# A convolution ahead of a quantized feed-forward block: its kernel stored backwards instead of its input reversed

### What is the reference?

```python
mask = (arange(L) < length[:, None])                  # L = 1024
u_m = u * mask[:, None, :]
dtA = (-exp(log_A_real) + 1j * A_imag) * exp(log_dt)[:, None]
K = 2.0 * einsum('hn,hnl->hl', Cs, exp(dtA[:, :, None] * arange(L))).real
y = irfft(rfft(u_m, 2 * L) * rfft(K, 2 * L))[..., :L] # causal convolution
y = (y + u_m * D[:, None]) * mask[:, None, :]
# feed-forward: w[k, n] = (q[k, n] - z[g, n] - 1) * s[g, n], g = k // 128
q = qweight[k // 8, :] >> (k % 8 * 4)[:, None] & 15
gate, up = y2 @ Wg, y2 @ Wu                           # y2: 2048 x 1024, Wg: 1024 x 2752
out = x + ((gate * sigmoid(gate) * up) @ Wd).astype(float16)
```

### What was edited?

The kernel is stored in DRAM backwards (the tables of exponents run backwards, and the padding stands behind it), so that the Toeplitz tile has its partitions in the reversed order. x is then neither reversed nor masked: it is loaded straight into `u_all`, transposed, and written back in place. What comes out of the convolution has its positions backwards within each block of 128; so gate and up need their rows backwards, and SyncE copies their words to DRAM in reversed order of rows during the convolution, with a second column of shifts for the order within a word. x's mask is left out of the input, since only positions behind a sequence's end are affected, which the output's mask clears. The chunks hold 8, 8, 16, 16 and 16 channels instead of 4 times 16; two are ready ahead of the loop. Tile 0's gate and up loads move ahead of the last two groups' Toeplitz loads.

```diff
-NHC = H // HC
+CHUNKS = ((0, 8), (8, 8), (16, 16), (32, 16), (48, 16))
+AHEAD = 2
-    t[:, C_B:C_B + 32] = np.arange(32)
-    t[:, C_A:C_A + 32] = 32 * np.arange(32)
+    t[:, C_B:C_B + 32] = np.arange(32)[::-1]
+    t[:, C_A:C_A + 32] = 32 * np.arange(32)[::-1]
...
-        turn_ps = [bank[0:2], bank[2:4]]
+        turn_ps = bank[0:2]
+        def x_in(g):
+            return u_all[:, g].rearrange("p c r -> p (c r)")
...
         def _(sp):
+            for g in range(3, NG):
+                sp.dma_start(x_in(g), x_rows(g)).then_inc(x_loaded[g], 16)
+            def store_kernels(c):
+                h0, n = CHUNKS[c]
+                sp.wait_ge(k_sb_ready, c + 1)
+                dst = bass.AP(kpad.tensor, h0 * KPAD, [[32, 32], [KPAD, n], [1, 32]])
+                sp.dma_start(dst, k_sb[:, 0:n, :]).then_inc(k_stored, 16)
+                sp.wait_ge(k_stored, 16 * (c + 1))
...
             store_kernels(0)
             load_toeplitz(0)
             load_toeplitz(1)
+            store_kernels(1)
+            def turn_rows(r):
+                for e, q in ((0, gq), (1, uq)):
+                    sp.dma_start(bass.AP(rows_back.tensor, (e * (HID // PACK) + 15 - r) * INTER,
+                                         [[16 * INTER, G], [INTER // 2, 2], [1, INTER // 2]]),
+                                 bass.AP(q.tensor, r * INTER, [[16 * INTER, G], [INTER // 2, 2], [1, INTER // 2]])
+                                 ).then_inc(rows_back_in, 16)
+            for g in range(NG - 2):
+                if g % 4 == 2 and AHEAD + g // 4 < NCH:
+                    store_kernels(AHEAD + g // 4)
+                if g == NG - 4:
+                    sp.wait_ge(rows_back_in, 16 * 32)
+                    load_weights("g", 0)
+                    load_weights("u", 0)
+                load_toeplitz(g + 2)
+                if g < 8:
+                    for r in (2 * g, 2 * g + 1):
+                        turn_rows(r)
...
         def _(pool):
-            for g in range(POOL_G):
-                pool.tensor_tensor(x_rev[:, g % 4, :].rearrange("p (c l) -> p c l", c=KT)[:, :, ::-1],
-                                   x_in[:, g % 4, :].rearrange("p (c l) -> p c l", c=KT),
-                                   mask_row[:].rearrange("p (c l) -> p c l", c=KT), ALU.mult
-                                   ).then_inc(rev_ready, 1)
...
         def _(act):
-            for g in range(6):
-                take_turned(g)
-            functions_right(0)
-            functions_left(0)
-            for g in range(6, NG):
-                take_turned(g)
+            take_turned(0)
+            functions_first(0)
+            take_turned(1)
+            functions_first(1)
+            functions_first(2)
+            for g in range(2, 8):
+                take_turned(g)
+            functions_right(0)
+            functions_left(0)
+            for g in range(8, NG):
+                take_turned(g)
+            functions_right(1)
+            functions_left(1)
...
         def _(dve):
-            mask_input(POOL_G)
-            mask_input(POOL_G + 1)
             take_kernel(0)
-            for g in range(POOL_G + 2, NG):
-                mask_input(g)
-            unpack_rows()
+            arguments(1)
+            reduce_right(1)
+            reduce_left(1)
+            combine(1)
+            take_kernel(1)
+            for g in range(NG):
+                c = AHEAD + g // 4
+                if g % 4 == 0 and c < NCH:
+                    arguments(c)
+                    reduce_right(c)
+                if g % 4 == 1 and c < NCH:
+                    reduce_left(c)
+                    combine(c)
+                if g % 4 == 2 and c < NCH:
+                    take_kernel(c)
+                take_conv(g)
+                if g == 3:
+                    unpack_rows()
+                if g == 5:
+                    take_scales()
...
         def _(pe):
+            for g in range(8):
                 turn(g)
             pe.wait_ge(par_ready, 8)
...
+            for g in range(8, 13):
                 turn(g)
...
             def convolve(hc, q):
-                    if q == 2 and hh == 1 and hc < NHC - 1:
-                        multiply_kernel(hc + 1)
+                    if g == 0 and hh == 2:
+                        multiply_kernel(1)
+                    if q == 2 and hh == 2 and AHEAD + hc < NCH:
+                        multiply_kernel(AHEAD + hc)
+                    if hh == 0:
+                        pe.wait_ge(u_all_ready, 2 * g + 2)
...
-                            toep[:, slot, P * d:P * d + P],
+                            toep[:, slot, P * (KT - 1 - d):P * (KT - d)],
...
-            pe.wait_ge(y_ready, 2 * NG)
+            pe.wait_ge(k_sb_ready, NCH)
```

More of the change, by code:

```diff
@@ L28 @@
 HALF_G = NG // 2
-KPAD = P + L
-POOL_G = 12
+KPAD = L + P
 TRING = 8
@@ L217, in build_program @@
         w["d"][1] = sb("wd1", [P, HID], F32R)
-        par_in, tab_in, len_in, lens_in = sem("par_in"), sem("tab_in"), sem("len_in"), sem("lens_in")
-        x_loaded = [sem(f"x_loaded{i}") for i in range(4)]
-        logs_in, mask_ready, u_all_ready = sem("logs_in"), sem("mask_ready"), sem("u_all_ready")
+        ai_loaded, c_loaded, d_loaded = sem("ai_loaded"), sem("c_loaded"), sem("d_loaded")
+        tab_in, ident_in_sb, lens_in = sem("tab_in"), sem("ident_in_sb"), sem("lens_in")
+        x_loaded = [sem(f"x_loaded{i}") for i in range(NG)]
+        logs_in, u_all_ready = sem("logs_in"), sem("u_all_ready")
         t_loaded = [sem(f"t_loaded{i}") for i in range(TRING)]
@@ L369, in load_weights @@
                 elif t == TAIL:
-                    for e, q in ((0, gq), (1, uq)):
+                    for e in range(2):
                         for g in range(G):
                             sp.dma_start(q_in[slot][:, g, M_TAIL * e:M_TAIL * e + M_TAIL],
-                                         bass.AP(q.tensor, P * t + rows * g,
+                                         bass.AP(rows_back.tensor, e * (HID // PACK) * INTER + P * t + rows * g,
                                                  [[INTER, 16], [0, PACK], [1, M_TAIL]])
@@ L384, in load_weights @@
                              ).then_inc(q_loaded[slot], 16)
+            for g in range(NG - 2):
+                if g % 4 == 2 and AHEAD + g // 4 < NCH:
+                    store_kernels(AHEAD + g // 4)
+                if g == NG - 4:
+                    sp.wait_ge(k_mm, NCH)
+                    sp.wait_ge(z_stored, 32)
+                    sp.wait_ge(rows_back_in, 16 * 32)
[6 more added lines that the diff above has]
+                if g == 5:
+                    sp.wait_ge(z_ready, 1)
+                    for part, n in ((0, P), (1, ROWS - P)):
+                        sp.dma_start(zscr[:, P * part:P * part + n, :].rearrange("m r n -> r m n"),
+                                     z_one[0:n, :, part, :]).then_inc(z_stored, 16)
             def load_x(hf, tt):
@@ L520, in functions_left, with functions_first @@
[L520 to L524, removed]
+            act.wait_ge(ident_in_sb, 16)
+            act.copy(ident16[:], ident[:]).then_inc(ident16_ready, 1)
+            def functions_first(i):
+                act.wait_ge(f_args, i + 1)
+                if i == 0:
+                    act.activation(exp_are[:], are_arg[:], ACT.Exp).then_inc(f_done, 1)
+                elif i == 1:
+                    act.activation(sn[:], arg_s[:], ACT.Sin).then_inc(f_done, 1)
+                else:
+                    act.activation(cs[:], arg_c[:], ACT.Sin).then_inc(f_done, 1)
@@ new lines, in functions_right, with functions_left @@
+            def functions_right(c):
+                n = CHUNKS[c][1]
+                act.wait_ge(f_args, c * 5 + 4)
+                act.activation(e_r[:, 0:n], e_r[:, 0:n], ACT.Exp).then_inc(f_done, 1)
+                act.wait_ge(f_args, c * 5 + 5)
+                act.activation(e_l[:, 0:n], e_l[:, 0:n], ACT.Exp).then_inc(f_done, 1)
+                act.wait_ge(f_args, c * 5 + 6)
+                act.activation(s_r[:, 0:n], s_r[:, 0:n], ACT.Sin).then_inc(f_done, 1)
+            def functions_left(c):
+                n = CHUNKS[c][1]
+                act.wait_ge(f_args, c * 5 + 7)
+                act.activation(p_1[:, 0:n], p_1[:, 0:n], ACT.Sin).then_inc(f_done, 1)
+                act.wait_ge(f_args, c * 5 + 8)
+                act.activation(p_2[:, 0:n], p_2[:, 0:n], ACT.Sin, bias=tab[:, C_NHPI:C_NHPI + 1]).then_inc(f_done, 1)
@@ L538, in _ @@
             functions_left(0)
-            for g in range(6, NG):
+            for g in range(8, NG):
                 take_turned(g)
-            for hc in range(NHC):
-                for q in range(4):
-                    g = hc * 4 + q
-                    if hc < NHC - 1 and q == 0:
-                        functions_right(hc + 1)
-                    if hc < NHC - 1 and q == 1:
-                        functions_left(hc + 1)
+            functions_right(1)
+            functions_left(1)
+            for g in range(NG):
```

(141 more changed lines are left out.)

175 lines of the change are left out of this document (39 added, 136 removed).

### What does the profiler show before the change?

How to read it: one execution, slowest core, us unless ns; L and a number is a source line. 1 busy time by engine, 2 the same in 40 slices (tenths; PEclk the granted TensorE clock), 3 DMA queues, 4 the chain that set the end, 5 groups by cost and what they waited for, 6 DMA issues and landing times.

```text
span 1256.3 us, 15416 instructions
## 1 busy us (share of the span) xinstructions
PE 1171.2 (93%) x5546; PEld 956.1 (76%) x5546; DVE 915.1 (73%) x915; ACT 844.8 (67%) x1383; POOL 237.3 (19%) x133
## 2 busy tenths in 40 slices
PE   2389899999999999999999979999999999999994
PEld 2389899867878878788787767878878878788772
DVE  8975672367777777777777778877777777777777
ACT  2342120388878788787887867777878788788862
POOL 5402110012121121211212374112121121211211
PEclk9689899999999999999999989999999999999996
DMA  5365556373443434434334246465343433434504
GB/s 174 106 241 203 170 204 244 115 187 100 110 109 91 122 99 103 115 93 120 99 104 113 71 108 175 130 202 171 99 118 95 119 100 102 116 93 119 142 9 192
DMA packets 147618, 162.79 MB, mean 130 GB/s; under 512 B 24710, under 2 KB 110918, under 8 KB 147542
## 3 DMA queue, kind: packets, MB, share of 16 engines
q1 hardware_dynamic: 147510, 161.78, 45.1%
q0 software_dynamic: 32, 0.03, 0.0%
HBM read 152.92 MB, written 8.82 MB: 129 GB/s over the span
## 4 chain that ended last, share of the span: by engine, by line
PE 81%; DVE 12%; issue 2%; DMA 2%; SPq 2%; ACT 1%; POOL 0%; DVEq 0%
PE pair L1034 24%; PE pair L1049 24%; PE pair L1065 24%; PE pair L993 8%; DVE acc L862 1%; SPq L379 1%; DVE p L619 1%; DMA x_fin<-in_x_dram 1%; DVE s_r L619 1%; DVE q_in L809 1%; DVE t L615 1%; DMA z_in<-zeros_plus_one 1%; DVE th_l L712 0%; PE pair L977 0%; DVE turns L717 0%
## 5 line engine op out<-in xcount | busy, mean ns | idle before, releaser
L862 DVE SCALAR_TENSOR_TENSOR acc<-pair,s_down,acc 128x1024 f32<-128x1024 f32 x336 | 431.0, 1283 | 216.9 <-PE pair L1065 216.7
L558 ACT ACTIVATE pair<-pair,ratio 128x512 f32<-128x512 f32 x616 | 383.1, 668 | 123.5 <-PE pair L1034 123.5
L577 ACT ACTIVATE pair<-pair,ratio 128x512 f32<-128x512 f32 x588 | 365.4, 661 | 130.8 <-PE pair L1049 130.8
L1034 PE MATMUL pair<-xs,wg 128*128 128x512 f32 x1408 | 391.8, 400 | 7.8 <-issue 5.3
L1049 PE MATMUL pair<-xs,wu 128*128 128x512 f32 x1344 | 372.2, 399 | 1.8 <-DVE sil L846 1.8
L1034 PEld LDWEIGHTS pair<-xs,wg 128*128 128x128 f32 x1408 | 263.4, 189 | 78.1 <-issue 7.4
L1049 PEld LDWEIGHTS pair<-xs,wu 128*128 128x128 f32 x1344 | 249.4, 189 | 69.0 <-issue 11.7
L1065 PE MATMUL pair<-mid_h,wd 128*128 128x512 f32 x704 | 279.6, 401 | 7.2 <-DVE acc L862 4.5
L1065 PE MATMUL pair<-mid_l,wd 128*128 128x512 f32 x672 | 263.9, 393 | 0.0
L469 POOL CAST mid_h<-sil 128x1024 fp32r<-128x1024 f32 (+1 forms) x44 | 45.7, 1039 | 869.5 <-DVE sil L846 851.2
L1065 PEld LDWEIGHTS pair<-mid_h,wd 128*128 128x128 f32 x704 | 133.0, 190 | 44.6 <-DVE acc L862 10.8
(11 more groups left out here) (149 smaller groups left out, 445.7 us busy)
## 6 DMA issues: line engine op xcount, KB each, us to landing
z_in<-zeros_plus_one SPq DMA_DIRECT2D x130, 256.0 KB, 4.6
toep<-kernel_padded SPq DMA_DIRECT2D x64, 512.0 KB, 4.3
q_in<-_L_ffn_gate_qweight_dram SPq DMA_DIRECT2D x336, 64.0 KB, 2.3
q_in<-in_L_ffn_up_qweight_dram SPq DMA_DIRECT2D x336, 64.0 KB, 2.2
q_in<-_L_ffn_down_qweight_dram SPq DMA_DIRECT2D x42, 512.0 KB, 5.7
toep<-in_x_dram SPq DMA_DIRECT2D x16, 512.0 KB, 4.3
x_fin<-in_x_dram SPq DMA_DIRECT2D x12, 512.0 KB, 7.9
out_dram<-x_fin SPq DMA_DIRECT2D x12, 512.0 KB, 6.9
```

Of the source, the lines that this page charges most:

```text
L558: act.activation(gate_ps[:, tb, :], gate_ps[:, tb, :], ACT.Copy, scale=ratio[:, 0, G * t + g:G * t + g + 1]).then_inc(gate_scaled, 1)
L577: act.activation(up_ps[:, tb, :], up_ps[:, tb, :], ACT.Copy, scale=ratio[:, 1, G * t + g:G * t + g + 1]).then_inc(up_scaled, 1)
L862: dve.scalar_tensor_tensor(out=acc[:, hid, :], in0=ps, scalar=scale, in1=acc[:, hid, :], op0=ALU.mult, op1=ALU.add).then_inc(down_taken, 1)
L1034: mm = pe.matmul(gate_ps[:, tb, :], w["g"][tau % 2][:, g, :], xs[:, part, g, 512 * tb:512 * tb + 512], start=g == 0 and part == 0, stop=pa ...
```

### How long did it take before?

| what | value |
|---|---|
| median of 3 executions | 1258.28 us (1256.48 to 1259.15) |
| the profiled execution | 1258.08 us, its span 1256.3 us |
| TensorE (PE) busy | 1171.2 us, 93% of the span |
| VectorE (DVE) busy | 915.1 us, 73% |
| ScalarE (ACT) busy | 844.8 us, 67% |
| GpSimd (POOL) busy | 237.3 us, 19% |
| chain that ended last | PE 81%, DVE 12%, issue 2%, DMA 2% |

### What was expected?

VectorE's chain was taken to bound the kernel until the first convolution matmul at 74.32 us, TensorE after it. Gains of 28.5 + 9.6 - 0.6 = 37.5 us gave 1220.5 us, range 1212 to 1232.

### Did it help?

Change in run time: -2.6%.

| | before | after |
|---|---|---|
| median time | 1258.72 us (1256.48 to 1260.45, 4 runs) | 1226.64 us (1225.68 to 1226.89, 4 runs) |
| ratio to before | | 0.974, 95% interval 0.9728 to 0.9753 |
| profiled execution, its span | 1258.08 us, 1256.3 us | 1226.89 us, 1225.1 us |

A forecast was written before the change was run, and what follows sets the result against it.

The forecast's parts named there:

- the front's total: Before the first convolution matmul: removed work less what is given back, so that matmul starts near 45.8 us, 28.5 us earlier.
- the term of 24 us: Chain on VectorE before 50 us: 12 instructions stretched beside GpSimd's reversing and masking of x, about 2.05 us each.
- the length work: At the kernel's front: length and mask work goes as well, saving 1.5 us.
- the chunk: VectorE's chain at the front: a first chunk of 8 channels halves instructions of 512 elements, saving 6 us.
- 3 given back: At the front: transposes waiting for x and the first store queued behind all of x cost 3 us together.
- the transposes of x ahead of the small ones: Front: 8 groups of x before the parameters, 13 before the first kernel multiplication; part of 3 us lost.
- the first store behind all of x: Front: the first store queues behind all of x's loads; part of the 3 us lost.
- 5.5 of waits: In the convolution: 5.5 us gained of TensorE's 6.4 us of waits for later chunks.
- 3 of clock: In the convolution: 3 us gained from the lower granted clock around TensorE's longest chunk wait.
- The strongest way to slower: In the convolution: slow DRAM to DRAM copies sharing the kernel loads' queue starve TensorE for 45 us, giving 1265 us; slower 0.03.
- the tile loop after it is untouched: Tile loop after the convolution: no change in time, so the whole 37.5 us gained earlier remains.
- 1.1 us booked for the last output's wait: End of the convolution: TensorE's 1.1 us wait for the last output is gained back.

### Why was the prediction right, and where it was wrong?

The forecast was 1220.5 us, with 1212 to 1232 for the range; measured were 1226.6 us. The direction, the main cause, the front's total and the range held. The total of the front was partly luck, since some of its terms missed in opposite directions; and a term that was left at zero, the loop over the 44 tiles of gate, up and down matmuls, took back 6.0 us in the profiles, which is about the whole difference.

**The main cause of the gain, and the term of 24 us.** The forecast said that GpSimd's passes lengthen 12 of VectorE's instructions on the way to the first kernel coefficients, from 0.2 to 0.7 us to about 2.3, and that this is most of the front's gain. That is shown from both sides. With the passes taken out of the kernel before, the left one of the two factors whose product is the first chunk's kernel was ready at 37.2 us instead of 62.4, 25.2 us earlier; the lengthening of the 12 instructions adds up to 25.1. With 12 passes put back into the changed kernel, for which nothing on VectorE's chain waits, a VectorE instruction of 0.22 us took 1.9, the first convolution matmul came 18.6 us later, and the kernel took 1246.2 us instead of 1226.6. The Trainium skill ("SBUF — State Buffer", section "SBUF: two separate sides") says that GpSimd and VectorE share a port pair that one of them holds for a whole instruction, and that this concerns VectorE's instructions with two SBUF inputs or in a two-port mode; the traces agree: one VectorE instruction lasted about as long as each pass, and with the 12 passes put back a reciprocal with one input, which ran beside a pass, kept its 0.53 us.

**What the forecast did not see: a second limit right behind the first.** Freed of the passes alone, the kernel before gained only 15.3 us, not 25. SyncE issues in program order, and 17 small loads (10.3 us of issuing) stood between x's last group and the store of the coefficients; TensorE waited 10.4 us for the first Toeplitz tile. With those 17 issued earlier, the first convolution matmul came at 51.1 us and not at 57.5, and the kernel took 1234.2 us. The change removes this limit without naming it: x goes straight to its place, no load of x waits for a slot, and the small loads are all issued by 29.9 us. The front's 29.0 us are thus three steps, each from its own kernel: passes gone, 74.3 to 57.5 us (16.8); SyncE's issues out of the way, to 51.1 (6.4); the rest, to 45.3 (5.8). That rest is the first chunk of 8 channels: the changed kernel with chunks of 16 starts its convolution at 51.35 us, 6.0 us later than with 8. So x's new route shows no gain beyond clearing the way for the store: with chunks of 16, the old route with its small loads moved starts at 51.1 us too.

**The front's sum.** Forecast were 28.5 us (24 for the stretching, 1.5 for the length work, 6 for the chunk, 3 given back), measured 29.0. The stretching and the chunk came nearly as forecast, 25 and 6 us. But the chain also starts 2.3 us earlier (its first instruction on the parameters at 3.54 us instead of 5.79), and 1.4 us of mask instructions moved behind the left factor. And more was given back than 3 us. The forecast named two reasons: the transposes of x ahead of the small ones, and the first store behind all of x. The first is there and larger: VectorE's wait at the parameters' transposes grew from 0.8 to 3.5 us, and from the left factor to the taking of the first multiplication's result 5.9 us passed, 4.5 before. Another 2.5 us of waits for ScalarE are new, so 6.6 us were given back in all. The second reason is not there: from coefficients to first matmul it was 5.5 us, 6.5 before.

**The convolution.** Forecast were 7.9 us net (5.5 of waits, 3 of clock, 0.6 given back), measured 6.9. The waits for later chunks gave 2.6 us and not 5.5: two remain, 2.2 and 1.6 us, since the next chunk's work begins only after the second small one (whose multiplication stands at 50.25 us, within the convolution) and VectorE is still stretched in it by GpSimd's passes over the convolution's outputs (two instructions took 3.45 us, where the same two take 1.42 alone). The other 4.3 us are matmuls at a higher clock, 3 forecast: TensorE was busy 153.4 us in the convolution's stretch and not 157.8, at a granted clock of 1.00 throughout, where the kernel before had 0.84 in the first 18.4 us of it and 0.82 around its longest wait. Of this 1.6 us is luck of the profiled execution: its first 32 matmuls took 4.79 us, but 6.41 to 6.45 us in three variants with the same first chunk.

**The strongest way to slower,** copies of word rows that starve TensorE, did not happen: without them the kernel took 1226.7 us.

**The step that failed: "the tile loop after it is untouched", with 1.1 us booked for the last output's wait.** The forecast took over into the time all that the front and the convolution gain. At the first gate matmul the changed kernel was 37.2 us ahead, where the forecast's sum was 37.5. At the end of the span it was 31.2 us ahead. The starts of GpSimd's cast in tiles 2, 19 and 28 of the kernel before, and then of the changed one, show where:

```profile
305.94 1.04 POOL L469 CAST mid_h<-sil 128x1024 fp32r<-128x1024 f32 x1 [18.94 <-DVE sil L846]
...
687.69 1.04 POOL L469 CAST mid_h<-sil 128x1024 fp32r<-128x1024 f32 x1 [18.93 <-DVE sil L846]
...
893.99 1.04 POOL L469 CAST mid_h<-sil 128x1024 fp32r<-128x1024 f32 x1 [18.93 <-DVE sil L846]
```

```profile
271.38 1.04 POOL L465 CAST mid_h<-sil 128x1024 fp32r<-128x1024 f32 x1 [18.94 <-DVE sil L852]
...
653.12 1.04 POOL L465 CAST mid_h<-sil 128x1024 fp32r<-128x1024 f32 x1 [18.94 <-DVE sil L852]
...
862.31 1.04 POOL L465 CAST mid_h<-sil 128x1024 fp32r<-128x1024 f32 x1 [18.94 <-DVE sil L852]
```

The lead is 34.6 us in tiles 2 and 19 and 31.7 in tile 28. So 2.7 us go in the first two tiles: 1.7 in a wait, 1.0 at a lower clock.

**The wait.** Tile 1's weights and tile 0's down weights are issued only after the last convolution output, so the earlier first gate matmul ends in a longer wait ahead of tile 1's up matmuls (3.12 us, 1.40 before). The eight kernels agree: it is 2.6 to 3.1 us in the four in which TensorE starts the gate without waiting for the last output, and 1.2 to 1.6 us in the four in which it waits. With TensorE's old wait put back the kernel took 1227.1 us, the same, and tile 1's up matmuls came no later after the convolution's end.

**The clock.** Behind the longer wait the granted clock was lower, by the windows of the changed kernel (stretch, length, busy us of the engines, granted clock, DMA share, GB/s):

```profile
202.60:222.00 19.40, 18.04 (x67) 10.22 (x66) 5.04 (x5) 18.74 (x31) 0.00 (x0) 1.00 0.52 133
222.00:226.00 4.00, 0.88 (x5) 0.33 (x3) 3.18 (x3) 1.33 (x3) 0.08 (x1) 0.81 0.79 194
226.00:231.40 5.40, 5.40 (x13) 4.24 (x14) 4.33 (x2) 3.31 (x5) 3.65 (x2) 0.51 0.52 143
231.40:240.00 8.60, 8.60 (x39) 6.92 (x38) 3.94 (x4) 8.06 (x14) 0.00 (x0) 1.00 0.81 201
```

For 5.4 us TensorE ran at the lower of its two levels (0.51, 1.2 GHz), against 3.5 us at 0.56 in the kernel before. That this follows from the longer wait is not shown: over the 5.4 us behind it the clock was 0.50 after a wait of 1.60 us in the kernel before without the passes, 0.73 after one of 2.59 us in the changed kernel without the copies, and 1.00 after waits of 1.23 us (the kernel before without the passes and with the small loads moved) and 1.26 us (the changed kernel with TensorE's wait back).

**The rest.** Another 2.9 us go between tiles 19 and 28, where the first half's results are added to x and stored. TensorE waited there 2.4 us for these sums and 1.3 for VectorE's product, 1.1 and 0.5 before, and VectorE 6.0 us for x's rows from DRAM, 4.3 before. Why is not settled: no run isolates it, and the length of the whole loop varies by as much between profiled executions. From first gate matmul to end of span it took 1016.6 us in the kernel before, 1019.9 and 1015.8 in the two kernels made from it by leaving out the passes, 1022.6 in the changed kernel, 1022.5, 1020.7 and 1019.3 in its variants with chunks of 16, with passes and without copies, and 1020.1 with the wait back.

### What carries over to other kernels?

Ahead of a stretch in which VectorE is the chain, look for GpSimd instructions that run beside it, and for one VectorE instruction to each of them: here 12 passes, whose results VectorE's chain did not use, cost it 25 us. When such a limit is removed, read off next what stands in the program order of the engine that issues the following transfer: 10 us of small issues hid behind it. And time that a stage's start gains counts only as far as its inputs move with it: an earlier first matmul whose next weights hang on an old event turns into a longer wait, here 3.1 us in place of 1.4.

### What did the runs show that was not expected?

The same program started its convolution at different speeds in different executions. The first 32 convolution matmuls took 4.79 us at a granted clock of 1.00 in the changed kernel's profile, but 6.45 us at 0.74 in the kernel that differs from it only by a wait 160 us later, and 6.41 to 6.44 us in two other variants with the same first chunk. In the first two TensorE had transposed until 42.9 us and then idled, 2.4 and 2.9 us. So 1.7 us of a profile at such a place are no property of the kernel.
